# Two graph-attention layers on eight cores: half of the ELU clamps on GpSimd, column spreads by DRAM, folded columns turned

### What is the reference?

```python
# x: (32, 256, 256) f32, adj: (32, 256, 256) int32
h = relu(layernorm(x))
Wh = h @ W                                   # layer 0, one head
e = leaky(s_i[:, :, None] + s_j[:, None, :]) # s = Wh @ a, two columns
x = x + leaky(softmax(where(adj > 0, e, -9e15), axis=1) @ Wh)
h = relu(layernorm(x))
# layers 1 and 2: mask = (adj > 0) | eye
def gat_layer(x, mask, W, a_src, a_dst, bias):
    xl = (x @ W).reshape(B, N, H, F)
    asrc = einsum('bnhf,hf->bnh', xl, a_src); adst = einsum('bnhf,hf->bnh', xl, a_dst)
    e = where(mask, leaky(asrc[:, :, None] + adst[:, None, :]), -1e9)
    return einsum('bsdh,bshf->bdhf', softmax(e, axis=1), xl) + bias
h = elu(gat_layer(h, ...))                   # layer 1: 4 heads of 128
x = x + gat_layer(h, ...)                    # layer 2: 1 head of 256
```

### What does the change do?

Eight of the 16 clamps between exp and elu are GpSimd's. The source columns of layer 1 are stored to DRAM as they lie in SBUF (node, tile) and loaded in that order; PReLU reads them with a stride of two elements. Those of layer 2's graphs 0 to 2 go the same way; graph 3 keeps TensorE's spread. The folded attention rows are turned by transposes of 128 columns, and VectorE picks (and for layer 2 adds) the columns that it needs. Three more of the p1T copies are VectorE's (8 and not 5 of 16), the mask of graphs 1 and 2 is made by VectorE, and the written order and the banks are made anew on all engines; of that only the end is shown.

```diff
-TURNS_BY_VECTOR = {(0, 2), (0, 3), (1, 2), (2, 0), (3, 0)}
+TURNS_BY_VECTOR = {(0, 0), (0, 3), (1, 3), (2, 0), (2, 2), (2, 3), (3, 1), (3, 2)}
+CLAMPS_BY_POOL = {(0, 1), (0, 2), (1, 3), (2, 1), (2, 2), (2, 3), (3, 1), (3, 3)}
...
+        def natural(columns):
+            return columns.rearrange("q p t -> q t p")
+
+        def by_tile(row):
+            return row.rearrange("q (t p) -> q t p", p=P)
...
+        def clamp(eng, g, hd):
+            eng.wait_ge(e1_ready, count(g, H, hd + 1))
+            e = e1[slot(g, hd, E_SLOTS)]
+            eng.tensor_scalar(e[:], e[:], 1.0, -1.0, ALU.min, ALU.add).then_inc(clamped(g, hd)[0], 1)
...
-            def spread_1(g):
-                sp.wait_ge(rows1_ready, count(g))
-                sp.dma_start(columns[g], rows1[g % 2][:]).then_inc(columns_out[g], 16)
...
+            def store_columns_1(g):
+                sp.wait_ge(cols1_ready, count(g, T))
+                sp.dma_start(columns[g, 1:1 + H].rearrange("h p t -> p h t"), cols1[g][:, 0]).then_inc(columns_out[1][g], 16)
...
+            def store_columns_2(g):
+                sp.wait_ge(xl2_ready[g], T)
+                sp.dma_start(columns[g, 1 + H].unsqueeze(2), xl2[g % 2][:, :, 0:1], allow_slow_non_contiguous=True).then_inc(columns_out[2][g], 16)
+
+            def load_columns_2(g):
+                sp.wait_ge(columns_out[2][g], 16)
+                sp.dma_start(src2[g][:], columns[g, 1 + H].unsqueeze(0).broadcast_to([P, P, T])).then_inc(src2_in[g], 16)
...
-                act.activation(y1[slot(g, hd, Y1_SLOTS)][:, t, :], src1[g % 2][:, hd, :], ACT.Prelu,
+                act.activation(by_tile(y1[slot(g, hd, Y1_SLOTS)][:, t, :]), natural(src1[g % 2][:, hd]), ACT.Prelu,
                                bias=cols1[g][:, 1, hd, t:t + 1], alpha=SLOPE).then_inc(y1_ready, 1)
...
+                    for j in range(KC):
+                        last = dve.tensor_reduce(w[2][:, j::KC, 0:2], turned[:, j].rearrange("p s (k c) -> p k s c", c=KC), axis=mybir.AxisListType.X, op=ALU.add)
...
-                    last = pe.matmul(bank[b][:, n * c:n * (c + 1)], folded[i][:, c * P:(c + 1) * P], pick, start=True, stop=True)
+                    last = turn(bank[b][:, c * P:(c + 1) * P], folded[i][:, c * P:(c + 1) * P])
...
-            def turn_columns(g, b, *before):
-                pe.wait_ge(cols1_ready, count(g, T))
-                free(before)
-                turn(bank[b][0:H * T, 0:P], cols1[g][:, 0].rearrange("p h t -> p (h t)")).then_inc(rows1_ps, 1)
```

ScalarE's order at the end, after the last exp of layer 1:

```diff
-            xl2_out(act, 2, 1, 7)
...
+            xl2_out(act, 2, 1, 5)
+            elu_exp(3, 1, 2)
+            exp_2(1, 1, 1)
+            p1T_out(act, 3, 3, 7)
+            elu_exp(3, 2, 4)
+            elu_exp(3, 3, 3)
+            prelu_2(2, 0)
+            prelu_2(2, 1)
+            xl2_out(act, 3, 1, 0)
...
```

More of the change, by code:

```diff
@@ L98, in gat_kernel @@
         p2T = copies(2, "p2T", [P, T, T, P])
-        rows1, src1 = copies(2, "rows1_", [H * T, P]), copies(2, "src1_", [P, H, T * P])
+        src0, src1, src2 = copies(G, "src0_", [P, P, T]), copies(2, "src1_", [P, H, P, T]), copies(G, "src2_", [P, P, T])
         Y1_SLOTS, P1T_SLOTS, E_SLOTS = 8, 6, 4
@@ L134, in gat_kernel @@
         far_ready, loops_ready = each_graph("far_ready"), each_graph("loops_ready")
-        rows1_ps, rows1_ready, columns_out, src1_in = sem("rows1_ps"), sem("rows1_ready"), each_graph("columns_out"), each_graph("src1_in")
+        columns_out = [each_graph(f"columns{n}_out") for n in range(3)]
+        src0_in, src1_in, src2_in = each_graph("src0_in"), each_graph("src1_in"), each_graph("src2_in")
         bc1_ps, y1_ready, s1_ready = sem("bc1_ps"), sem("y1_ready"), sem("s1_ready")
@@ L160, in p1T_ready, with clamped @@
             return (p1T_by_dve if by_dve else p1T_by_act), before
+        def natural(columns):
+            return columns.rearrange("q p t -> q t p")
+        def by_tile(row):
+            return row.rearrange("q (t p) -> q t p", p=P)
+        def clamped(g, hd):
+            by_pool = (g, hd) in CLAMPS_BY_POOL
+            before = sum(((i, j) in CLAMPS_BY_POOL) == by_pool for i in range(G) for j in range(H) if (i, j) <= (g, hd))
+            return (clamped_by_pool if by_pool else clamped_by_dve), before
+        def clamp(eng, g, hd):
+            eng.wait_ge(e1_ready, count(g, H, hd + 1))
+            e = e1[slot(g, hd, E_SLOTS)]
+            eng.tensor_scalar(e[:], e[:], 1.0, -1.0, ALU.min, ALU.add).then_inc(clamped(g, hd)[0], 1)
         def w_columns(i):
@@ L335, in deliver @@
                 sp.dma_start(out[g][:, t, columns], x_sb[g][:, t, columns]).then_inc(out_done, 16)
[L337 to L340, removed]
+            store_columns_1(0)
+            load_columns_1(0)
+            store_columns_1(1)
+            load_columns_1(1)
+            store_columns_1(2)
+            load_columns_1(2)
+            store_columns_1(3)
+            store_columns_2(0)
+            load_columns_1(3)
+            load_columns_2(0)
+            store_columns_2(1)
+            load_columns_2(1)
+            deliver(0, 0, 1)
+            deliver(0, 1, 2)
+            store_columns_2(2)
+            load_columns_2(2)
+            deliver(1, 0, 3)
+            deliver(1, 1, 4)
+            deliver(2, 0, 5)
+            deliver(2, 1, 6)
+            deliver(3, 0, 7)
             deliver(3, 1, 8, RIGHT)
@@ L373, in _, with prelu_0 @@
             more_constants()
-            sums_of_quads()
             rstd_of(0, 0)
             rstd_of(0, 1)
-            far_of(pool, 1)
             rstd_of(0, 2)
-            far_of(pool, 2)
             far_of(pool, 3)
+            rstd_of(0, 3)
             rstd_of(1, 0)
-            rstd_of(0, 3)
             rstd_of(1, 1)
             rstd_of(1, 2)
+            clamp(pool, 0, 1)
+            clamp(pool, 0, 2)
             rstd_of(1, 3)
+            clamp(pool, 1, 3)
+            clamp(pool, 2, 1)
+            clamp(pool, 2, 2)
+            clamp(pool, 2, 3)
+            clamp(pool, 3, 1)
+            clamp(pool, 3, 3)
         @block.scalar
         def _(act):
-            def prelu_0(g, t, b):
+            def prelu_0(g, t, b=None):
                 if g >= 2:
                     act.wait_ge(hp_ps, count(g - 2))
-                act.wait_ge(bc0_ps, count(g))
-                act.activation(y0[g % 2][:, t, :], bank[b][:, 0:NN], ACT.Prelu, bias=cols0[g][:, t, 1:2],
+                src, dst = natural(src0[g][:]) if b is None else bank[b][:, 0:NN], y0[g % 2][:, t, :]
+                act.wait_ge(*((src0_in[g], 16) if b is None else (bc0_ps, 1 + sum(i < g for i in SPREAD_0))))
+                act.activation(dst if b is not None else by_tile(dst), src, ACT.Prelu, bias=cols0[g][:, 1, t:t + 1],
                                alpha=SLOPE).then_inc(y0_ready, 1)
@@ L446, in _ @@
             hT_half_out(act, 0, 1, 2)
+            hT_out(act, 0, 1, 3)
             prelu_0(0, 0, 7)
@@ L457, in _ @@
             hp_out(0, 1)
[L458 to L462, removed]
+            prelu_0(2, 0, 4)
+            folded_out(act, 1, 5)
+            hT_out(act, 0, 3, 2)
+            prelu_0(2, 1, 4)
             exp_0(2, 0)
-            hp_out(1, 1)
+            hp_out(1, 6)
+            hT_out(act, 1, 0, 5)
             exp_0(2, 1)
[L466 to L471, removed]
+            wh_out(act, 2, 0, 3)
+            wh_out(act, 2, 1, 7)
+            prelu_0(3, 0, 1)
+            xl1a_out(act, 0, 0, 4)
+            prelu_0(3, 1, 1)
             exp_0(3, 0)
-            hp_out(2, 4)
+            xl1a_out(act, 0, 1, 6)
+            hp_out(2, 3)
+            hT_out(act, 1, 1, 5)
             exp_0(3, 1)
[L475 to L480, removed]
+            folded_out(act, 2, 4)
+            wh_out(act, 3, 0, 0)
+            xl1b_out(act, 0, 0, 7)
+            xl1b_out(act, 0, 1, 7)
+            wh_out(act, 3, 1, 2)
             prelu_1(0, 0, 0)
@@ L505, in _ @@
             elu_exp(0, 0, 4)
+            p1T_out(act, 0, 1, 3)
+            prelu_1(1, 2, 0)
             exp_1(1, 0, 0)
-            hT_out(act, 1, 3, 2)
+            prelu_1(1, 2, 1)
+            prelu_1(1, 3, 0)
+            p1T_out(act, 0, 2, 5)
+            exp_1(1, 0, 1)
+            elu_exp(0, 1, 2)
+            prelu_1(1, 3, 1)
             xl1b_out(act, 2, 0, 7)
-            exp_1(1, 0, 1)
-            prelu_1(1, 2, 0)
+            elu_exp(0, 2, 5)
             xl1b_out(act, 2, 1, 7)
-            elu_exp(0, 1, 5)
@@ L550, in _ @@
-            prelu_2(0, 1, 7)
-            p1T_out(act, 2, 1, 6)
-            elu_exp(2, 0, 3)
+            prelu_1(3, 0, 1)
+            p1T_out(act, 2, 1, 4)
+            prelu_2(0, 1)
             exp_1(2, 3, 1)
-            exp_2(0, 0, 0)
-            prelu_1(3, 0, 1)
+            xl2_out(act, 1, 0, 7)
+            xl2_out(act, 1, 1, 2)
             prelu_1(3, 1, 0)
+            prelu_1(3, 1, 1)
+            exp_2(0, 0, 3)
             exp_1(3, 0, 0)
+            prelu_1(3, 2, 0)
+            elu_exp(2, 1, 1)
@@ L573, in _ @@
+            elu_exp(2, 2, 4)
+            prelu_1(3, 3, 0)
```

(290 more changed lines are left out.)

318 lines of the change are left out of this document (86 added, 232 removed).

### What did one profiled run look like?

The page is one execution under the profiler, slowest core; times in us unless marked ns, Lnnn a source line. Parts: engine busy times, 40 slices in busy tenths (PEclk is TensorE's granted clock), DMA queues, the critical chain, the costliest instruction groups (busy, mean ns, idle before and its releaser), DMA issues. The chain is left out here.

```text
span 95.6 us, 1901 instructions; the slowest of 8 cores (94.0 to 95.6 us)
## 1 busy us (share of the span) xinstructions
PE 87.7 (92%) x472; PEld 71.0 (74%) x472; DVE 76.2 (80%) x312; ACT 68.7 (72%) x197; POOL 15.5 (16%) x31
## 2 busy tenths in 40 slices
PE   6979388999999999989999999999999999997870
PEld 2439174898788778868887888888988888886560
DVE  0553389889949879989999999999999996593770
ACT  4011038779378899999999999999899995706310
POOL 5033074965620040040000000000000000000000
PEclk9999999999999999999999999999999999999999
DMA  1989899910003501600440000800001011001033
GB/s 42 138 245 240 301 372 364 307 69 7 0 0 27 194 5 21 199 3 9 58 161 0 0 0 2 202 24 0 7 0 55 0 55 55 0 7 58 0 110 110
DMA packets 5178, 8.23 MB, mean 86 GB/s; under 512 B 656, under 2 KB 3120, under 8 KB 5168
## 3 DMA queue, kind: packets, MB, share of 16 engines
q1 hardware_dynamic: 5024, 8.11, 29.5%
q10 hardware_dynamic: 144, 0.00, 0.1%
HBM read 7.05 MB, written 1.06 MB: 85 GB/s over the span
## 5 line engine op out<-in xcount | busy, mean ns | idle before, releaser
L1026 PE MATMUL bank<-w_sb,hT 128*128 128x258 f32 (+2 forms) x96 | 23.4, 387 | 1.8 <-DVE hT L154 1.8
L1026 PEld LDWEIGHTS bank<-w_sb,hT 128*128 128x128 f32 x96 | 17.6, 190 | 5.2 <-DVE hT L154 2.2
L420 ACT ACTIVATE y<-y,shift 128x256 f32<-128x256 f32 x32 | 16.2, 509 | 0.0
L1085 PE MATMUL bank<-p1T,xl 128*128 128x256 f32 x64 | 16.0, 380 | 0.0
L1096 PE MATMUL bank<-w_sb,h2T 128*128 128x258 f32 x64 | 15.7, 383 | 0.0
L414 ACT ACTIVATE y<-src,cols 128x256 f32<-128x256 f32 x32 | 15.1, 509 | 0.3 <-DMA src<-columns 0.3
L665 DVE CUSTOM_DVE_ANT_0 y<-y,far 128x256 f32<-128x256 f32 x32 | 13.0, 413 | 0.9 <-ACT y L414 0.7
L959 PE MATMUL bank<-ident,y 128*128 128x128 f32 x80 | 12.6, 276 | 1.3 <-DVE y L261 1.0
L1096 PEld LDWEIGHTS bank<-w_sb,h2T 128*128 128x128 f32 x64 | 11.7, 190 | 1.7 <-issue 0.3
L959 PEld LDWEIGHTS bank<-ident,y 128*128 128x128 f32 x80 | 9.5, 141 | 4.5 <-DVE y L261 1.9
L1085 PEld LDWEIGHTS bank<-p1T,xl 128*128 128x128 f32 x64 | 11.4, 191 | 1.3
(11 more groups left out here) (70 smaller groups left out, 132.2 us busy)
## 6 DMA issues: line engine op xcount, KB each, us to landing
src<-columns SPq DMA_DIRECT2D x4, 512.0 KB, 4.4
adj_sb<-inputs SPq DMA_DIRECT2D x4, 256.0 KB, 8.8
w_sb<-inputs SPq DMA_DIRECT2D x2, 512.0 KB, 10.6
out<-x_sb SPq DMA_DIRECT2D x7, 128.0 KB, 1.7
x_sb<-inputs SPq DMA_DIRECT2D x3, 256.0 KB, 7.9
w1T_raw<-inputs SPq DMA_DIRECT2D x1, 512.0 KB, 8.8
w2T_raw<-inputs SPq DMA_DIRECT2D x1, 512.0 KB, 10.9
x_sb<-inputs SPq DMA_DIRECT2D x2, 128.0 KB, 2.4
```

Source lines behind the costliest of these rows:

```text
L420: act.activation(y[:, t, :], y[:, t, :], ACT.Exp, bias=shift1[g][:, hd, t:t + 1], scale=-1.0, accum_out=den1[g][:, hd, t:t + 1]).then_inc( ...
L1026: last = pe.matmul(dst, hT[n][g % 2][:, c, t * P:(t + 1) * P], w[n][:, c, columns], start=(c == 0), stop=(c == KC - 1))
L1085: last = pe.matmul(bank[b][:, 0:NN], xl1[g % XL1_SLOTS][:, st, hd, :], pT[:, st * NN:(st + 1) * NN], start=(st == 0), stop=(st == T - 1))
```

### What were the times without the change?

| | |
|---|---|
| median of 3 runs | 97.61 us (97.35 to 99.37) |
| the profiled execution | 97.28 us, span 95.6 us on its slowest core |
| spans of the 8 cores | 94.0 to 95.6 us |
| busy: PE, DVE, ACT, POOL | 87.7, 76.2, 68.7, 15.5 us |
| weight loads (PEld) | 71.0 us |
| DMA | 8.23 MB, 5178 packets, of them 656 under 512 B |

### Did it help?

The changed kernel takes 172.76 us (median of 4 runs, 171.87 to 173.48), against 98.49 us (4 runs) for the kernel before on the same chip. Two of those four (99.37 and 99.44 us) and one of the changed kernel fell in a slower state of the chip, and without them it is 172.5 against 97.5 us: 1.77 times as long, 95% interval 1.756 to 1.784. The forecast was 96.0 us. The profiled execution took 173.48 us, with a span of 171.5 us on its slowest core.

A forecast was written before the change was run, and what follows sets the result against it. Full engines, TensorE foremost, were taken to bound 30 to 80 us: 97.6 - 1.1 (TensorE) - 0.3 (tail) - 0.2 (start of layer 1) = 96.0 us, range 94.4 to 97.9.

The forecast's parts named there:

- a store in 8-byte pieces: Start of layer 1, before 30 us: the new store's cost, set against some 0.5 us saved; 0.2 us net gain kept.
- a saving of 0.5 us at the start of layer 1: Before 30 us: the first spread of layer 1 loses a turn and a copy, some 0.5 us.
- shrinks by what the fullest engine loses: 30 to 80 us: three engines full together, no DMA waited for beyond 0.3 us; TensorE's loss sets the gain, about 1.1 us.
- The prediction's strongest case for a slower kernel: GpSimd's clamps take 2 us, VectorE stands before half of eight elus 0.5 us each: 98.5 us; slower by over 2%: 0.12.
- the 1.0 estimated: A half-size clamp on GpSimd: about 1 us by estimate, against 0.29, hidden where other work is queued.
- Slower loads of layer 2's columns: Layer 2's column loads, added on top of the clamp delays in the slower case of 98.5 us; no size of their own.
- The gain of 1.6 us: Whole kernel, 97.6 to 96.0 us: 1.1 from TensorE, 0.3 from the tail, 0.2 from the start of layer 1.
- the 1.1 us for saved transposes: TensorE, 30 to 80 us: four turns of layer 1's columns and six of spreads go, 0.11 us each, about 1.1 us.

### Why was the prediction wrong?

The forecast was 96.0 us; the kernel took 172.8.

- **What failed: the price of the stores.** The prediction set "a store in 8-byte pieces" against a saving of 0.5 us at the start of layer 1 and kept 0.2 us of it, so that store was priced at 0.3 us more than before, from no row. For layer 2's three stores its sum had no term at all. It said the stretch from 30 to 80 us "shrinks by what the fullest engine loses", since no DMA was waited for there. That was true of a store of eight 512-byte rows, which let its load be issued 1.25 us after it. The new stores, 4 KB in 512 pieces of 8 B and 1 KB in 256 pieces of 4 B, landed in 3.8 to 8.5 and 9.7 to 17.7 us (medians of each core). The engines were full before only as long as their data came in time, and with transfers that long between them their busy time was no longer the limit.
- **The main cause, shown.** Writing columns to DRAM as they lie in SBUF packs 8 or 16 tiny pieces into each 64 B. With the same bytes written in rows of 512 B, and all else of the change kept, the kernel took 98.4 us: 74.4 of the about 75 us lost are these stores and the loads that they slow. With only layer 2's stores in rows it took 119.3 us, so layer 2's part is 53.5 us and layer 1's 20.9, taken off in this order. The two DRAM paths alone, put into the kernel before, took 174.0 and 175.7 us. It is not the number of pieces: as many pieces, each 64 B or more from the next, landed in 1.8 to 2.9 us and the kernel took 101.1 us, where the same kernel with the pieces packed took 149.3 (in both the loads read the input and not what was stored, and each ran once).
- **A rule on small transfers, beside the runs.** The page "DMA: Bandwidth & Descriptors" of the Trainium skill, section Specifications, gives 512 B as the smallest transfer at line rate and says of smaller ones: "below this, SDMA does read-modify-write". The runs agree that rows of 512 B are the quickest (1.24 us from the store's issue to the load's). But pieces of 4 to 8 B that lie 64 B or more apart landed in 1.8 to 2.9 us; by these runs the large price comes where many such writes are packed together. That they wait for each other's read and write of one line would explain this and is an inference; no trace shows the line. What the trace shows is where the time lies: the packets of a 1 KB store were all recorded within 2 us of its issue, and it counted as landed 16.9 us after it.
- **How the loss spread.** ScalarE waited 55.0 us for three loads of layer 2 and 11.2 us for one of layer 1. It works in written order, so work of other graphs stood behind each wait; VectorE's masks and TensorE's projections stood behind ScalarE. Part of it is the loads themselves: those of 128 KB took 5.3 to 14.5 us after a store in small pieces, 2.9 to 3.8 after one in rows. Part is TensorE's clock. It was granted 1.00 (2.4 GHz) before; after each of the four stretches in which all engines stood still it was 0.50 (1.2 GHz), from 88 to 106 us for example, with TensorE idle from 81 to 102, and its mean over the changed kernel was 0.79 to 0.80. TensorE's busy time rose from 87.7 to 98.9 us with 14 matmul instructions fewer.
- **The prediction's strongest case for a slower kernel was not this one.** It was GpSimd clamps of 2 us, with VectorE standing before half of eight elus. The clamps took 1.10 us, near the 1.0 estimated, and VectorE waited 1.3 us for them in all. "Slower loads of layer 2's columns" was in that sentence, for the last 0.5 us of its 98.5; the slow thing was first of all the store, and layer 2's stores with their loads cost 53.5 us.
- **The gain of 1.6 us did not come either.** With the stores in rows the kernel took 98.4 us against 97.5 (ratio 1.010, interval 1.002 to 1.018). TensorE's busy time on the slowest core was 87.7 us, as before: the 1.1 us for saved transposes did not show in it. On that core ScalarE waited 2.6 us for layer 2's first load, which was issued 0.76 us behind a 512 KB load and read 7.5 us later, and TensorE stood 2.4 us right after. The two transposes that the load replaced took 0.38 us. The prediction gave this path no time of its own. How much of the missing gain is this wait, and how much the new order, wasn't taken apart.

### What carries over to other kernels?

Before a transpose on a compute engine is replaced by a DMA that scatters, count the pieces and where they land: 512 pieces of 8 B took 4 to 8 us and 256 pieces of 4 B 10 to 18 us when packed, 2 to 3 us when each lay 64 B or more from the next, and rows of 512 B 1.2 us. A column's way through DRAM is store, landing and load in series, so give it its own term in the sum, and look what is queued ahead of the load. Full engines in a profile bound a kernel only while every transfer between them stays as short as it was.

### What did the runs show of the hardware that was not expected?

- A store of 1 KB took 16.9 us while the DMA engines' busy share was 0.01, and its packets were all recorded in the first 2 us. A slow store need not show in the DMA share; the waits and the landings show it. The slow loads behind such stores do show there: from 80 to 100 us the share was 0.42 at 31 GB/s, where the kernel before had 0.39 at 105 GB/s from 30 to 40 us.
- Pieces of 4 or 8 B are not dear by themselves: 1.8 to 2.9 us for 256 or 512 of them, if each lies 64 B or more from the next. With four of one partition 16 B apart (and partitions 512 B apart) it was 3.3 to 5.3 us; two side by side, with partitions 128 B apart, made no difference.
- A broadcast load of 128 KB from memory just written in small packed pieces took 5.3 to 14.5 us (medians of the cores), from memory just written in rows 2.9 to 3.8, and, beside the same packed stores, from memory not written at all 2.8 to 3.7.
